# Gate and up projections as seven block products instead of eight, and rotation passes moved in attention, in one transformer layer on eight cores

## The chip, the cores and the metric

The kernel runs on the 8 cores of one Trainium2 chip. It is compared by its time in microseconds of the device, which is that of the slowest of the 8 cores. All cores run the same program on their own rows and do not talk to each other. Times are medians over runs; spans and stretches are from one profiled execution.

## The reference

One transformer layer in two steps, on x of shape (4, 2048, 2048):

```python
x = x + attn(layernorm(x))    # 16 query heads and 4 key/value heads of 128, rotation of q and k, causal
x = x + ffn(layernorm(x))

def ffn(x):                   # 5632 hidden, 2048 model; wq are integers 0..255, zero point 128
    gate = silu(x @ ((wq_gate - 128) * s_gate[:, None]).T)
    up   =      x @ ((wq_up   - 128) * s_up[:, None]).T
    return (gate * up) @ ((wq_down - 128) * s_down[:, None]).T
```

## The kernel before

Each core owns 1024 of a batch's 2048 rows, as 8 tiles of 128, and holds keys and values for all 2048 rows. Two cores share a batch. Matrices are bf16 (the DMA converts integers and f32 on the way), sums are f32 in the 8 PSUM banks of 512 columns. Every engine has its list of work written out by hand, in order, with semaphores; an engine that waits holds all that is behind it. SyncE's queue loads x, tables and residual and writes the output; GpSimd's queue loads the weights.

*Start (`stage_a`).* VectorE takes the statistics of an x tile, ScalarE normalizes it (`apply_x`), TensorE transposes it and ScalarE evicts the transposed tile (`evict_xt`, L574). Keys of a chunk of four tiles need all its evictions, and values need the four w_v pieces (L344). In `evict_xt`, tile 4 was normalized behind the evictions of tile 2 and so ahead of those of tile 3.

*Attention.* 16 heads of 12 units. In a unit TensorE does the scores of one unit (L392), the weighted sum and the row sums of the unit two back (L414, L422, L425), and a block of the next head's queries (L363). ScalarE takes the exponentials (L626), VectorE masks or adds (L785, L791). For the next head, VectorE also rotates the queries in four passes for each half of 512 tokens (`part_q` 0 to 3: L693, L695, L698, L703), takes the maximum of the squared norms of each half (`max_q`, L754), which TensorE sums with ones (`norms_q`, L377, into the one bank 7, the odd half behind the even half's maximum), and with ScalarE's help a bias for the exponential (`bias_q`, L766). In its order of work, passes 1 and 2 of the second half stand in unit 9, the even maximum at the start of unit 10, pass 3 in unit 10, the odd maximum at the start of unit 11.

*Projection.* 32 groups of 16 matmuls (`project`, L460), residual added by VectorE (L840), statistics, layernorm by ScalarE (L646), transposes (L475) and evictions (L650) into x2T. After the projection the last tile's transposes stand behind the first 32 matmuls of gate and up.

*Gate and up.* 44 chunks of 128 hidden columns. For each of gate and up: a weight tile of 128x2048 (eight buffers), dequantized by VectorE (L829, minus 128), then 32 matmuls of 128x512 (L492) into two banks; ScalarE's Silu on the gate (L659), VectorE's product with the up (L859) into the bf16 tile guT. TensorE works two chunks ahead in the other four banks:

```python
for hc in range(1, HCN):
    for w in range(2):
        e.wait_ge(deq_done, 2 * hc + w + 1)
        if hc >= 2:
            e.wait_ge((silu_done, gu_done)[w], hc - 1)
        ffn_in(hc, w, (0, 1), True)
```

*Down.* 1408 matmuls (L523) in four quarters of 512 columns, weights dequantized by VectorE (L852), outputs scaled and added to the residual (L879, L883).

Of the kernel before, what the change touches and what calls it, by code (L numbers as in the profile page):

```python
# [14 lines left out]
NT = 16  # L15
# [65 lines left out]

def build():
# [25 lines left out]
    mask = nc.alloc_sbuf_tensor("s_mask", [128, 256], BF16)  # L108
# [7 lines left out]
    epsv = nc.alloc_sbuf_tensor("s_epsv", [128, 1], F32)  # L116
    sgt = nc.alloc_sbuf_tensor("s_sgt", [128, HCN], F32)
# [5 lines left out]
    def at(name, off_kb, shape, dtype):  # L123
# [22 lines left out]
    wo = [at(f"a_wo{h}", 4 * h, [128, M], BF16) for h in range(HEADS)]  # L146
    x2T = at("c_x2T", 112, [128, MCN * 1024], BF16)
# [19 lines left out]
    def bankb(b):  # L167
# [32 lines left out]
    def sync(y):  # L200
# [35 lines left out]
        y.wait_ge(t2_mm, 2 * OWN)  # L236
        y.dma_start(sdb.ap(), bass.AP(dsd.tensor, 0, [[0, 128], [1, M]])).then_inc(sd_in, 16)
        y.wait_ge(x2n_done, OWN)
        y.wait_ge(r_out[0], 16 * OWN // 2)
        y.wait_ge(r_out[1], 16 * OWN // 2)  # L240
        for t in range(OWN):
            y.dma_start(rsl[t].ap(), drbuf[t * 128:(t + 1) * 128, 0:512]).then_inc(rs_in[t], 16)
# [11 lines left out]
    def gpsimd(q):  # L254
        q.wait_ge(x_in[1], 16)
        q.dma_start(wk[0].ap(), dwk[0]).then_inc(wk_in[0], 16)
        q.wait_ge(x_in[3], 16)
        for g in range(1, G):
            q.dma_start(wk[g].ap(), dwk[g]).then_inc(wk_in[g], 16)
        q.wait_ge(x_in[1], 32)  # L260
        for i in range(4):
            q.dma_start(wv[i].ap(), dwv[i]).then_inc(wv_in[i], 16)
# [21 lines left out]
        for i in range(2 * HCN):  # L284
            if i == 4:
                q.wait_ge(o_done, 2 * HEADS)
                q.wait_ge(xln_done, NT)
            if i >= 8:
                q.wait_ge((g_mm, u_mm)[i % 2], (i - 8) // 2 + 1)
            q.dma_start(wt[i % 8].ap(), dwgu[i]).then_inc(wt_in[i % 8], 16)  # L290
        q.wait_ge(r_done, 4 * OWN)
        for i in range(4 * NGRP):
            if i >= 5:
                j = i - 5
                if j % NGRP >= NGRP - 2:
                    q.wait_ge(dt_mm, (j // NGRP + 1) * OWN)
                else:
                    q.wait_ge(d_mm, (j // NGRP) * (NGRP - 2) + j % NGRP + 1)
            q.dma_start(wd[i % 5].ap(), dwd[i]).then_inc(wd_in[i % 5], 16)

    def tensor(e):
# [185 lines left out]
        def ffn_in(hc, w, pieces, signal):  # L487

            b0 = (4 if hc % 2 else 0) + 2 * w
            for mc in range(MCN):  # L490
                for p in pieces:
                    mm = e.matmul(bank(b0 + p), wt[(2 * hc + w) % 8].ap()[:, mc * 128:(mc + 1) * 128],  # L492
                                  x2T.ap()[:, mc * 1024 + p * 512:mc * 1024 + (p + 1) * 512],
                                  start=(mc == 0), stop=(mc == MCN - 1))
            if signal:
                mm.then_inc((g_mm, u_mm)[w], 1)

        e.wait_ge(deq_done, 2)
        e.wait_ge(r_done, 4 * OWN - 1)
        e.wait_ge(t2_ev, 8)  # L500
        ffn_in(0, 0, (0,), False)
        ffn_in(0, 1, (0,), False)
        transpose_x2(OWN - 1)
        e.wait_ge(r_done, 4 * OWN)
        e.wait_ge(t2_ev, 2 * OWN)
        ffn_in(0, 0, (1,), True)
        ffn_in(0, 1, (1,), True)
        for hc in range(1, HCN):
            for w in range(2):
                e.wait_ge(deq_done, 2 * hc + w + 1)  # L510
                if hc >= 2:
                    e.wait_ge((silu_done, gu_done)[w], hc - 1)
                ffn_in(hc, w, (0, 1), True)

        def down(mc4, hcg, hh, t):
            i, hc = mc4 * NGRP + hcg, 4 * hcg + hh
            if hcg == 0 and hh == 0:
                if mc4:
                    e.wait_ge(sc_done, (mc4 - 1) * OWN + t + 1)
                elif t == 0:  # L520
                    e.wait_ge(silu_done, HCN)
                    e.wait_ge(gu_done, HCN)
            return e.matmul(bank(t), guT[hc].ap()[:, t * 128:(t + 1) * 128],  # L523
                            wd[i % 5].ap()[:, hh * 512:(hh + 1) * 512],
                            start=(hc == 0), stop=(hc == HCN - 1))
# [20 lines left out]
    def scalar(s):  # L546
        s.preload_act_table_set("natural_log_exp_and_others")
        s.wait_ge(eps_done, 1)
# [21 lines left out]
        def evict_xt(t):  # L570
# [84 lines left out]
        for hc in range(HCN):  # L655
            s.wait_ge(g_mm, hc + 1)
            if hc >= 2:
                s.wait_ge(gu_done, hc - 1)
            s.activation(gsil[hc % 2].ap(), bank(4 if hc % 2 else 0, 2), AF.Silu,  # L659
                         scale=sgt.ap()[:, hc:hc + 1]).then_inc(silu_done, 1)  # L660

    def vector(v):
        v.memset(epsv.ap(), EPS).then_inc(eps_done, 1)

# [135 lines left out]
        for U in range(NU + 2):  # L800
# [7 lines left out]
            if h + 1 < HEADS:  # L808
# [4 lines left out]
                elif u == 5:  # L813
                    part_q(2, a)
                elif u == 6:
                    part_q(3, a)
                elif u == 8:
                    part_q(0, b)
                elif u == 9:
                    part_q(1, b)  # L820
                    part_q(2, b)
                elif u == 10:
                    part_q(3, b)
                elif u == 11:
# [29 lines left out]

        v.wait_ge(sc_in, 32)
        for hc in range(HCN):
            v.wait_ge(u_mm, hc + 1)
            v.wait_ge(silu_done, hc + 1)
            v.scalar_tensor_tensor(guT[hc].ap(), bank(6 if hc % 2 else 2, 2),  # L859
                                   sut.ap()[:, hc:hc + 1], gsil[hc % 2].ap(), ALU.mult,  # L860
                                   ALU.mult).then_inc(gu_done, 1)
            if hc >= 2 and hc + 2 < HCN:
                dequantize(2 * (hc + 2))
                dequantize(2 * (hc + 2) + 1)
            if hc == HCN - 2:
                down_dequantize(0)
                down_dequantize(1)

        v.wait_ge(sd_in, 16)
        for mc4 in range(4):  # L870
# [3 lines left out]
            for t in range(OWN):  # L874
# [4 lines left out]
                v.tensor_tensor(ost[t].ap(), bank(t), sdb.ap()[:, mc4 * 512:(mc4 + 1) * 512],  # L879
# [99 lines left out]
```

## Time and profile before

| | |
|---|---|
| median of 3 runs | 1561.3 us (1560.12 to 1563.65) |
| profiled execution, its time | 1565.94 us |
| its span, slowest core (5) | 1564.3 us; all cores 1550.5 to 1564.3 us |
| granted TensorE clock, by core | 0.990 to 0.997 |
| TensorE busy | 1474.0 us, 94% |
| VectorE, ScalarE, GpSimd busy | 524.2, 411.5, 125.1 us |
| gate and up, matmuls L492 | 2816, 608.1 us busy |
| down, matmuls L523 | 1408, 308.1 us busy |

The page of the profile has busy times per engine, the chain of work that ended last, and the costliest groups of instructions. A group's idle time is what the engine stood still just before it, with what released it. A matmul's length in the rows (379 ns) is longer than its distance to the next (216 ns), since matmuls are pipelined. The granted clock is a share of 2.4 GHz; 0.50 is 1.2 GHz.

### The profile page before, as it was taken

How to read it: one execution, taken by the hardware profiler on the slowest of the kernel's cores; microseconds unless marked ns; L12 is line 12 of the kernel's file. 1: busy time of each engine (PE TensorE's matmuls, PEld its weight loads, DVE VectorE, ACT ScalarE, POOL GpSimd, SP SyncE). 2: the span in 40 equal slices, each digit the busy share in tenths (PEclk: the TensorE clock that was granted, in tenths of full speed). 3: DMA queues.
4: the chain of work that ended last, by engine and by line, in shares of the span. 5: the costliest groups of instructions: out<-in, count | busy, mean ns of one | idle time of the engine just before them, and what ended most of it. 6: DMA issues, size and time to landing. Idle time of an engine off the chain costs nothing.

```text
span 1564.3 us, 19685 instructions; the slowest of 8 cores (1550.5 to 1564.3 us)
## 1 busy us (share of the span) xinstructions
PE 1474.0 (94%) x7280; PEld 691.1 (44%) x7280; DVE 524.2 (34%) x915; ACT 411.5 (26%) x542; POOL 125.1 (8%) x208
## 2 busy tenths in 40 slices
PE   1799988898888999999999999999999999999998
PEld 1344444444444444444444444444444444444443
DVE  3865455555556334211111111111111113131313
ACT  5764266676666332300000000000000000000000
POOL 0000011111111000000000000000001000000000
PEclk9999999999999999999999999999999999999999
DMA  9922132223202953554444444454446135767662
GB/s 248 262 87 41 27 55 54 37 47 55 55 14 31 206 178 125 154 89 76 73 81 76 73 81 75 74 81 74 75 81 100 22 63 126 133 132 126 128 128 67
DMA packets 40123, 145.09 MB, mean 93 GB/s; under 512 B 4960, under 2 KB 5088, under 8 KB 35808
## 3 DMA queue, kind: packets, MB, share of 16 engines
q0 software_dynamic: 24768, 90.19, 34.8%
q1 hardware_dynamic: 15264, 53.66, 10.8%
q8 instruction: 61, 1.00, 0.3%
q14 instruction: 30, 0.25, 0.1%
HBM read 217.23 MB, written 16.78 MB: 150 GB/s over the span
## 4 chain that ended last, share of the span: by engine, by line
PE 88%; DMA 4%; DVE 3%; ACT 2%; issue 2%; SPq 0%; DVEq 0%; POOL 0%; ACTq 0%; POOLq 0%
PE ps L492 39%; PE ps L523 20%; PE ps L460 7%; PE ps L363 7%; PE ps L344 3%; PE ps L414 3%; PE ps L392 3%; PE ps L329 3%; DMA a_xst<-x_kv 2%; PE ps L425 2%; DMA a_wv<-w_v 2%; ACT a_PT L626 2%; DVE s_qmx L754 1%; DVE a_t L698 1%; DVE a_t L695 1%
## 5 line engine op out<-in xcount | busy, mean ns | idle before, releaser
L492 PE MATMUL ps<-c_x2T,d_wt 128*128 128x512 bf16 x2816 | 608.1, 379 | 1.7 <-ACT c_x2T L650 1.7
L492 PEld LDWEIGHTS ps<-c_x2T,d_wt 128*128 128x128 bf16 x2816 | 275.5, 98 | 333.9 <-issue 1.9
L523 PE MATMUL ps<-e_wd,d_gu 128*128 128x512 bf16 x1408 | 308.1, 383 | 1.6 <-DVE d_gu L859 1.6
L859 DVE SCALAR_TENSOR_TENSOR d_gu<-ps,s_sut,d_gsil 128x1024 bf16<-128x1024 f32 x44 | 56.5, 1284 | 502.8 <-PE ps L492 502.8
L523 PEld LDWEIGHTS ps<-e_wd,d_gu 128*128 128x128 bf16 x1408 | 138.7, 99 | 171.0 <-issue 15.0
L659 ACT ACTIVATE d_gsil<-ps,s_sgt 128x1024 f32<-128x1024 f32 x44 | 49.0, 1114 | 545.2 <-PE ps L492 545.2
L626 ACT ACTIVATE a_PT<-ps,s_nbq 128x1024 bf16<-128x1024 f32 x192 | 169.6, 901 | 81.3 <-PE ps L392 70.3
L363 PE MATMUL ps<-a_xlT,a_wq 128*128 128x512 bf16 x512 | 131.5, 382 | 0.5 <-DVE s_qmx L754 0.5
L460 PE MATMUL ps<-a_wo,a_oT 128*128 128x512 bf16 x512 | 114.9, 386 | 0.0
L290 POOL DMA_DIRECT2D d_wt<-w_gu x88 | 46.9, 536 | 648.7 <-PE ps L492 621.8
L852 DVE TENSOR_SCALAR e_wd<-e_wd 128x2048 bf16<-128x2048 bf16 x44 | 30.2, 692 | 200.5 <-DMA e_wd<-w_d 200.5
L392 PE MATMUL ps<-a_qT,a_KT 128*128 128x512 bf16 (+3 forms) x384 | 94.6, 328 | 2.5 <-ACT a_PT L626 2.5
L414 PE MATMUL ps<-a_PT,a_VT 128*128 128x512 bf16 (+3 forms) x384 | 94.6, 328 | 0.5 <-DVE a_PT L785 0.5
L460 PEld LDWEIGHTS ps<-a_wo,a_oT 128*128 128x128 bf16 x512 | 50.5, 99 | 61.0 <-issue 9.7
L329 PE MATMUL ps<-a_xlT,a_wk 128*128 128x512 bf16 x256 | 61.0, 394 | 11.3 <-ACT a_xlT L574 9.4
L363 PEld LDWEIGHTS ps<-a_xlT,a_wq 128*128 128x128 bf16 x512 | 48.1, 98 | 51.5 <-issue 6.3
L344 PE MATMUL ps<-a_wv,a_xlT 128*128 128x512 bf16 x256 | 58.9, 383 | 5.8 <-DMA a_wv<-w_v 5.8
L272 POOL TENSOR_TENSOR a_sqq<-a_qraw 128x512 bf16<-128x512 f32 x32 | 33.2, 1037 | 311.7 <-ACT a_qraw L600 311.7
L785 DVE TENSOR_TENSOR a_PT<-a_PT,s_mask 128x256 bf16<-128x256 bf16 x128 | 37.2, 291 | 58.5 <-ACT a_PT L626 56.7
L829 DVE TENSOR_SCALAR d_wt<-d_wt 128x2048 bf16<-128x2048 bf16 x88 | 56.6, 685 | 0.0
L425 PE MATMUL ps<-a_PT,s_ones 128*128 128x512 bf16 (+3 forms) x256 | 55.8, 300 | 0.0
L392 PEld LDWEIGHTS ps<-a_qT,a_KT 128*128 128x128 bf16 x384 | 36.1, 98 | 44.3 <-issue 8.6
(66 smaller groups left out, 826.4 us busy)
## 6 DMA issues: line engine op xcount, KB each, us to landing
d_wt<-w_gu POOLq DMA_DIRECT2D x88, 512.0 KB, 5.2
e_wd<-w_d POOLq DMA_DIRECT2D x44, 512.0 KB, 5.3
a_xst<-x_kv SPq DMA_DIRECT2D x16, 1024.0 KB, 14.1
a_wq<-w_q POOLq DMA_DIRECT2D x16, 512.0 KB, 5.3
a_wo<-w_o POOLq DMA_DIRECT2D x16, 512.0 KB, 7.3
c_xo<-x_kv SPq DMA_DIRECT2D x8, 1024.0 KB, 7.6
r_buf<-c_rt SPq DMA_DIRECT2D x8, 1024.0 KB, 4.7
e_rsl<-r_buf SPq DMA_DIRECT2D x32, 256.0 KB, 7.2
```

Source lines behind the costliest of these rows:

```text
L329: mm = e.matmul(bank(2 + i % 2), wk[g].ap()[:, mc * 128:(mc + 1) * 128], xlT[c].ap()[:, mc * 512:(mc + 1) * 512], start=(mc == 0), stop=(m ...
L344: mm = e.matmul(bank(4 + t % 2), xlT[c].ap()[:, mc * 512 + j * 128:mc * 512 + (j + 1) * 128], wv[mc // 4].ap()[:, (mc % 4) * 512:(mc % 4 + ...
L363: mm = e.matmul(bank(7), wq[h % 3].ap()[:, mc * 128:(mc + 1) * 128], xlT[c].ap()[:, mc * 512:(mc + 1) * 512], start=(mc == 0), stop=(mc == ...
L392: mm = e.matmul(bank(2 * (U % 2) + j)[:, c0:512], KT.ap()[:, g * T + j * 1024 + kp * 128: g * T + j * 1024 + (kp + 1) * 128], qT[h % 2].ap ...
L414: e.matmul(bank(4 + half)[:, c0:512], VT.ap()[:, (8 * j + kp) * 512 + g * 128:(8 * j + kp) * 512 + (g + 1) * 128], PT[U % 4].ap()[:, j * 5 ...
L425: mm = e.matmul(bank(6)[:, c0:512], ones.ap(), PT[U % 4].ap()[:, j * 512 + c0:(j + 1) * 512], start=(first and j == 0), stop=(last and j = ...
L460: mm = e.matmul(bank(n % 6), oT.ap()[:, h * 1024 + k * 128:h * 1024 + (k + 1) * 128], wo[h].ap()[:, p * 512:(p + 1) * 512], start=(h == 0) ...
L492: mm = e.matmul(bank(b0 + p), wt[(2 * hc + w) % 8].ap()[:, mc * 128:(mc + 1) * 128], x2T.ap()[:, mc * 1024 + p * 512:mc * 1024 + (p + 1) * ...
L523: return e.matmul(bank(t), guT[hc].ap()[:, t * 128:(t + 1) * 128], wd[i % 5].ap()[:, hh * 512:(hh + 1) * 512], start=(hc == 0), stop=(hc = ...
L626: s.activation(PT[U % 4].ap().rearrange("p (j q) -> p j q", j=2)[:, :, c0:512], bank(2 * (U % 2), 2).rearrange("p (j q) -> p j q", j=2)[:, ...
L829: v.tensor_scalar(wt[i % 8].ap(), wt[i % 8].ap(), -128.0, None, ALU.add).then_inc(deq_done, 1)
L859: v.scalar_tensor_tensor(guT[hc].ap(), bank(6 if hc % 2 else 2, 2), sut.ap()[:, hc:hc + 1], gsil[hc % 2].ap(), ALU.mult, ALU.mult).then_in ...
```

## The change

Gate and up are computed in 44 sets. A set holds the gate or the up weights of two chunks of 128 hidden columns: even sets gate, odd sets up. The weights are a 2x2 matrix of blocks (two chunks by two halves of 1024 of the contraction), the inputs another (two halves of the contraction by two halves of 512 tokens). The four block results come from seven products of 8 matmuls instead of eight, in the order PLACE = 2, 5, 1, 4, 3, 7, 6, each into its own bank, banks in rotation (`m_bank`).

For this, five sums or differences of weight blocks (`weight_piece`, 128x1024 bf16) are made by VectorE for each set, and five of input blocks once for each tile pair (`x_sums`). The zero point is now taken off by ScalarE (`dequantize`, two passes of 128x2048 a set). ScalarE evicts products 2 and 5 (`keep`); VectorE makes eight f32 sums a set. ScalarE applies Silu to the gate's four blocks in even sets, VectorE makes the four gated products in odd sets (`gated`). Weight tiles have three buffers (`wset`). VectorE makes the weight sums of set q+1 between the sums of set q (`spare`); TensorE begins a set when all five are there.

In attention, passes 1 and 2 of the second half leave unit 9: pass 1 goes to the end of unit 11, ahead of `bias_q`, and passes 2 and 3 to units 0 and 1 of the next head. At the start, tile 4 is normalized behind the evictions of tile 3, and the first two w_v loads wait for x tile 6 instead of 7. The down projection's first weight loads, and the loads of the column scales and the residual, wait for the last sets; its banks are reordered (DBANK); some tiles have other places.

```diff
@@ gpsimd, weight loads
+        for i in range(NSET):
+            if i == 1:
+                q.wait_ge(ao_mm, NPC)
+            if i >= 3:
+                q.wait_ge(m_mm[6], i - 2)
+            for r in range(2):
+                q.dma_start(wset[i % 3].ap()[:, r * 2048:(r + 1) * 2048],
+                            dwgu[2 * (2 * (i // 2) + r) + i % 2]).then_inc(ws_in[i % 3], 16)
@@ sync
-        y.wait_ge(t2_mm, 2 * OWN)
+        y.wait_ge(m_mm[6], NSET)
         y.dma_start(sdb.ap(), bass.AP(dsd.tensor, 0, [[0, 128], [1, M]])).then_inc(sd_in, 16)
@@ tensor
+        def product(q, k):
+            n, w0 = PLACE.index(k), WSTART[k]
+            if n and q:
+                e.wait_ge((s2_done, s5_done, t1_done, c21_done, c12_done, c11_done)[n - 1], q)
+            elif q >= 2:
+                e.wait_ge(c22_done, q - 1)
+            for c in range(8):
+                mm = e.matmul(bank(m_bank(q, k)), wset[q % 3].ap()[:, w0 + c * 128:w0 + (c + 1) * 128],
+                              moving[k](c), start=(c == 0), stop=(c == 7))
+            mm.then_inc(m_mm[k], 1)
+        product(0, 2)
+        transpose_x2(OWN - 1)
+        e.wait_ge(t2_ev, 2 * OWN)
...
+        for q in range(1, NSET):
+            e.wait_ge(ws_done, 5 * (q + 1))
+            for k in PLACE:
+                product(q, k)
@@ scalar
-            if t < 3:
+            if t < 2:
                 apply_x(t + 2)
-            elif 4 <= t < NT - 1:
+            elif 3 <= t < NT - 1:
                 apply_x(t + 1)
...
+        for q in range(NSET):
+            if q + 1 < NSET:
+                dequantize(q + 1, 0)
+            keep(q, 2, 0, f_done, s2_done)
+            keep(q, 5, 1, h_done, s5_done)
+            if q + 1 < NSET:
+                dequantize(q + 1, 1)
+            if q % 2 == 0:
+                s.wait_ge(c21_done, q + 1)
+                silu(q // 2, 0, 1)
...
@@ vector
-                elif u == 9:
-                    part_q(1, b)
-                    part_q(2, b)
-                elif u == 10:
-                    part_q(3, b)
                 elif u == 11:
+                    part_q(1, b)
                     bias_q(h + 1)
+            if u < 2 and 1 <= h < HEADS:
+                part_q(2 + u, 2 * h + 1)
...
+        def spare(q, *steps):
+            for i in steps:
+                if q + 1 < NSET:
+                    weight_piece(q + 1, i)
+                elif i < 2:
+                    down_dequantize(i)
...
+        for q in range(NSET):
+            v.wait_ge(m_mm[1], q + 1)
+            v.wait_ge(s2_done, q + 1)
+            v.tensor_tensor(t, m[1], cs[0].ap(), ALU.subtract).then_inc(t1_done, 1)
+            v.wait_ge(t1_done, q + 1)
+            v.wait_ge(s5_done, q + 1)
+            v.tensor_tensor(t, t, cs[1].ap(), ALU.subtract).then_inc(e_done, 1)
+            spare(q, 0)
+            v.wait_ge(m_mm[4], q + 1)
+            v.tensor_tensor(cs[0].ap(), cs[0].ap(), m[4], ALU.add).then_inc(c21_done, 1)
+            v.wait_ge(m_mm[3], q + 1)
+            v.tensor_tensor(cs[1].ap(), cs[1].ap(), m[3], ALU.add).then_inc(c12_done, 1)
+            spare(q, 1)
+            v.tensor_tensor(cs[2].ap(), cs[0].ap(), t, ALU.add).then_inc(f_done, 1)
+            v.tensor_tensor(cs[3].ap(), cs[1].ap(), t, ALU.add).then_inc(h_done, 1)
+            spare(q, 2)
+            if up:
+                gated(q, 0, c21_done, 1)
+                gated(q, 1, c12_done, 0)
+            v.wait_ge(m_mm[7], q + 1)
+            v.tensor_tensor(cs[2].ap(), cs[2].ap(), m[7], ALU.add).then_inc(c11_done, 1)
+            spare(q, 3)
+            v.wait_ge(m_mm[6], q + 1)
+            v.tensor_tensor(cs[3].ap(), cs[3].ap(), m[6], ALU.add).then_inc(c22_done, 1)
+            spare(q, 4)
+            if up:
+                gated(q, 2, c11_done, 0)
+                gated(q, 3, c22_done, 1)
```

## Rows read from the trace of the kernel before

**Rows 1.** the page: span, busy time of each engine, chain that ended last
```profile
span 1564.3 us, 19685 instructions; the slowest of 8 cores (1550.5 to 1564.3 us)
PE 1474.0 (94%) x7280; PEld 691.1 (44%) x7280; DVE 524.2 (34%) x915; ACT 411.5 (26%) x542; POOL 125.1 (8%) x208
PE 88%; DMA 4%; DVE 3%; ACT 2%; issue 2%; SPq 0%; DVEq 0%; POOL 0%; ACTq 0%; POOLq 0%
```

**Rows 2.** stretches: us, busy us of each engine (x instructions), granted clock, DMA share, GB/s
```profile
519.60:639.60 120.00, 120.00 (x626) 57.09 (x624) 49.90 (x83) 34.92 (x44) 2.12 (x4) 0.97 0.54 160
649.20:1250.30 601.10, 600.99 (x2784) 272.25 (x2784) 104.51 (x125) 50.12 (x45) 45.50 (x85) 1.00 0.47 80
```

**Rows 3.** waits of TensorE: us in total, times, longest
```profile
PE ps L377 <- DVE s_qmx L754: 34.8, 15, 2.3
PE ps L329 <- ACT a_xlT L574: 9.4, 1, 9.4
PE ps L344 <- DMA a_wv<-w_v: 5.8, 2, 4.9
```

**Rows 4.** timeline of VectorE in unit 9 of a head: start, length
```profile
373.50 0.69 DVE L695 TENSOR_TENSOR a_t<-a_qraw,a_sin 64x512 f32<-64x512 f32 x1
374.93 0.69 DVE L754 TENSOR_REDUCE s_qmx<-ps 128x1 f32<-128x512 f32 x1
```

**Rows 5.** timeline of TensorE behind it, idle time before in brackets
```profile
375.77 0.38 PE L377 MATMUL ps<-a_sqq,s_ones 128*128 128x512 bf16 x1 [2.32 <-DVE s_qmx L754]
```

**Rows 6.** stretches behind two of the 15 holes, columns as before
```profile
333.90:337.30 3.40, 3.40 (x10) 1.22 (x8) 1.11 (x5) 2.23 (x4) 0.00 (x0) 0.50 1.00 200
356.00:360.00 4.00, 4.00 (x23) 1.96 (x21) 1.72 (x6) 3.31 (x6) 0.00 (x0) 1.00 0.64 126
```

**Rows 7.** TensorE at the first values, and the stretch that follows
```profile
80.06 1.44 PE L344 MATMUL ps<-a_wv,a_xlT 128*128 128x512 bf16 x3 [4.90 <-DMA a_wv<-w_v]
...
80.00:84.00 4.00, 3.94 (x10) 1.50 (x11) 0.00 (x0) 0.59 (x1) 0.00 (x0) 0.50 0.36 143
```

**Rows 8.** groups by line and shape: busy us, mean ns, idle before
```profile
L879 DVE TENSOR_TENSOR e_ost<-ps,e_sdb 128x512 f32<-128x512 f32 x32 | 22.1, 691 | 33.3 <-PE ps L523 33.3
L785 DVE TENSOR_TENSOR a_PT<-a_PT,s_mask 128x256 bf16<-128x256 bf16 x128 | 37.2, 291 | 58.5 <-ACT a_PT L626 56.7
L791 DVE TENSOR_TENSOR a_psm<-a_PT 128x512 bf16<-128x512 bf16 x64 | 27.0, 422 | 60.0 <-ACT a_PT L626 33.6 <-PE ps L425 25.3
L859 DVE SCALAR_TENSOR_TENSOR d_gu<-ps,s_sut,d_gsil 128x1024 bf16<-128x1024 f32 x44 | 56.5, 1284 | 502.8 <-PE ps L492 502.8
L646 ACT ACTIVATE c_x2n<-c_rt,s_rst 128x2048 bf16<-128x2048 f32 x8 | 16.7, 2094 | 1.1
L659 ACT ACTIVATE d_gsil<-ps,s_sgt 128x1024 f32<-128x1024 f32 x44 | 49.0, 1114 | 545.2 <-PE ps L492 545.2
```

**Rows 9.** timeline of VectorE in the down projection
```profile
1329.42 0.69 DVE L879 TENSOR_TENSOR e_ost<-ps,e_sdb 128x512 f32<-128x512 f32 x1 [0.61 <-PE ps L523]
1330.22 0.69 DVE L883 TENSOR_TENSOR e_ost<-e_ost,e_rsl 128x512 f32<-128x512 f32 x1
1330.83 0.69 DVE L852 TENSOR_SCALAR e_wd<-e_wd 128x2048 bf16<-128x2048 bf16 x1
```

**Rows 10.** timeline from gate and up to the down projection
```profile
1246.79 3.40 PE L492 MATMUL ps<-c_x2T,d_wt 128*128 128x512 bf16 x15
...
1250.36 1.28 DVE L859 SCALAR_TENSOR_TENSOR d_gu<-ps,s_sut,d_gsil 128x1024 bf16<-128x1024 f32 x1 [11.33 <-PE ps L492]
...
1251.79 1.46 PE L523 MATMUL ps<-e_wd,d_gu 128*128 128x512 bf16 x6 [1.61 <-DVE d_gu L859]
```

**Rows 11.** timeline around the last layernorm, ScalarE and TensorE
```profile
643.07 2.09 ACT L646 ACTIVATE c_x2n<-c_rt,s_rst 128x2048 bf16<-128x2048 f32 x1
...
646.37 1.06 PE L475 MATMUL ps<-s_ident,c_x2n 128*128 128x128 bf16 x16
649.15 1.02 PE L492 MATMUL ps<-c_x2T,d_wt 128*128 128x512 bf16 x4 [1.72 <-ACT c_x2T L650]
```

More of the change, by code:

```diff
@@ L283, in gpsimd @@
             q.dma_start(wo[h].ap(), dwo[h]).then_inc(wo_in1, 16)
[L284 to L291, printed above, removed]
+        q.wait_ge(o_done, 2 * HEADS)
+        q.wait_ge(xln_done, NT)
+        for i in range(NSET):
[6 more added lines that the diff above has]
+                            dwgu[2 * (2 * (i // 2) + r) + i % 2]).then_inc(ws_in[i % 3], 16)
         for i in range(4 * NGRP):
@@ L485, in tensor @@
             project(k, 3)
[L487 to L496, printed above, removed]
@@ L500, in tensor @@
+        e.wait_ge(ws_done, 5)
+        e.wait_ge(r_done, 27)
         e.wait_ge(t2_ev, 8)
-        ffn_in(0, 0, (0,), False)
-        ffn_in(0, 1, (0,), False)
+        product(0, 2)
         transpose_x2(OWN - 1)
+        e.wait_ge(t2_ev, 2 * OWN)
         e.wait_ge(r_done, 4 * OWN)
[L505 to L513, printed above, removed]
+        product(0, 5)
@@ L515, in down @@
+        e.wait_ge(xs_done, 16)
+        product(0, 1)
+        e.wait_ge(xs_done, 18)
+        product(0, 4)
+        e.wait_ge(xs_done, 20)
+        for k in (3, 7, 6):
+            product(0, k)
+        for q in range(1, NSET):
+            e.wait_ge(ws_done, 5 * (q + 1))
+            for k in PLACE:
+                product(q, k)
         def down(mc4, hcg, hh, t):
@@ L520, in down @@
                 elif t == 0:
-                    e.wait_ge(silu_done, HCN)
-                    e.wait_ge(gu_done, HCN)
-            return e.matmul(bank(t), guT[hc].ap()[:, t * 128:(t + 1) * 128],
+                    e.wait_ge(gu_done, 2 * HCN - 4)
+                    e.wait_ge(c22_done, NSET - 1)
+                elif t < 8:
+                    e.wait_ge((t1_done, s2_done, c21_done, s5_done, c12_done, c11_done,
+                               c22_done)[t - 1], NSET)
+            elif mc4 == 0 and hcg == NGRP - 2 and hh == 0 and t == 0:
+                e.wait_ge(gu_done, 2 * HCN)
+            return e.matmul(bank(DBANK[t]), guT[hc].ap()[:, t * 128:(t + 1) * 128],
                             wd[i % 5].ap()[:, hh * 512:(hh + 1) * 512],
@@ L639, in scalar, with dequantize @@
                 bound_q(h + 1)
+        def dequantize(q, i):
+            if i == 0:
+                s.wait_ge(ws_in[q % 3], 32 * (q // 3 + 1))
+            half = wset[q % 3].ap()[:, i * 2048:(i + 1) * 2048]
+            s.activation(half, half, AF.Identity, bias=zpv.ap()).then_inc(wz_done, 1)
         for k in range(OWN):
+            if k == 4:
+                dequantize(0, 0)
+                dequantize(0, 1)
             scale_and_offset(k, bn2_step, rs2_step)
@@ L654, in scalar, with silu, keep @@
         s.wait_ge(sc_in, 32)
[L655 to L660, printed above, removed]
+        def silu(p, i, row):
+            if p:
+                s.wait_ge(gu_done, 4 * (p - 1) + i + 1)
+            s.activation(gsil[i].ap(), cs[i].ap(), AF.Silu,
+                         scale=sgt.ap()[:, 2 * p + row:2 * p + row + 1]).then_inc(silu_done, 1)
+        def keep(q, k, i, readers, done):
+            s.wait_ge(m_mm[k], q + 1)
+            if q:
+                s.wait_ge(readers, q)
+            if q % 2:
+                s.wait_ge(silu_done, 4 * (q // 2) + i + 1)
+            elif q:
+                s.wait_ge(gu_done, 4 * (q // 2 - 1) + i + 1)
+            s.copy(cs[i].ap(), bank(m_bank(q, k))).then_inc(done, 1)
+        for q in range(NSET):
[6 more added lines that the diff above has]
+            if q % 2 == 0:
+                if q == 0:
+                    s.wait_ge(r_out[1], 16 * OWN // 2)
+                s.wait_ge(c21_done, q + 1)
+                silu(q // 2, 0, 1)
+                s.wait_ge(c12_done, q + 1)
+                silu(q // 2, 1, 0)
+                s.wait_ge(c11_done, q + 1)
+                silu(q // 2, 2, 0)
+                s.wait_ge(c22_done, q + 1)
+                silu(q // 2, 3, 1)
     def vector(v):
         v.memset(epsv.ap(), EPS).then_inc(eps_done, 1)
+        v.memset(zpv.ap(), -128.0).then_inc(eps_done, 1)
         def stats(src, t, i, bn):
@@ L845, in vector @@
             aggregate(k, bn2_step)
-            if k >= 4:
-                dequantize(2 * (k - 4))
-                dequantize(2 * (k - 4) + 1)
+            if k == 4:
+                for i in range(5):
+                    weight_piece(0, i)
+            elif k > 4:
+                x_sums(k - 5)
+        x_sums(3)
         def down_dequantize(i):
@@ new lines, in gated, with free_sum @@
+        def gated(q, i, done, row):
+            p = q // 2
+            hc = 2 * p + row
+            col = 512 * (i in (1, 3))
+            v.wait_ge(silu_done, 4 * p + i + 1)
+            v.wait_ge(done, q + 1)
+            v.scalar_tensor_tensor(guT[hc].ap()[:, col:col + 512], cs[i].ap(),
+                                   sut.ap()[:, hc:hc + 1], gsil[i].ap(), ALU.mult,
+                                   ALU.mult).then_inc(gu_done, 1)
+        def free_sum(q, i):
+            if q % 2:
+                v.wait_ge(silu_done, 4 * (q // 2) + i + 1)
+            elif q:
+                v.wait_ge(gu_done, 4 * (q // 2 - 1) + i + 1)
@@ L878, in vector @@
                     v.wait_ge(o_out[t], 16 * mc4)
[L879 removed]
+                v.tensor_tensor(ost[t].ap(), bank(DBANK[t]), sdb.ap()[:, mc4 * 512:(mc4 + 1) * 512],
                                 ALU.mult).then_inc(sc_done, 1)
```

114 lines of the change are left out of this document (79 added, 35 removed).

## The prediction

> **What bounds the kernel now.** First the page: the eight cores' spans lie within 14 us, so one core stands for all; TensorE is busy for 94% of the span and carries 88% of the chain that ended last, VectorE is busy for 34% [rows 1]. Then the stretches: in gate and up, 649.2 to 1250.3 us, TensorE is busy 601.0 of 601.1 us with 2784 matmuls, so 0.2159 us each, at clock 1.00, and VectorE for 104.5 us [rows 2]. A matmul less there is worth its 0.2159 us as long as nothing else becomes late. Last the waits of TensorE, for the holes that are there: 15 times 2.3 us for the maxima L754, 9.4 us for the first evictions L574, 5.8 us for w_v [rows 3].
>
> **The attention edit.** In unit 9 of a head VectorE runs two rotation passes, the first at 373.50, and only then the even maximum at 374.93 [rows 4], whose end releases TensorE's L377 at 375.77, after 2.32 us of waiting [rows 5]. Without the passes the maximum can start at 373.50: 1.43 us earlier in 15 heads, **-21.5 us**; 0.9 us of each hole stays. Of the moved passes one lands ahead of the bias (L766), which comes some 0.5 us later after its exponential; the other two go into units 0 and 1 of the next head, whose second half is read from unit 4 on. The matmul that needs the exponential behind the bias comes two units later, so I cost these at nothing; without that cover it is 0.5 x 15 = 7.5 us at most. Two of this core's 15 holes were followed by 3.4 us at half the granted clock (1.2 of 2.4 GHz), of which the first stands in the rows, the other 13 by none, as at 356 us [rows 6]. Half a clock for 3.4 us costs 1.7 us. Holes of 0.9 us should not do that: **-3.4 us**.
>
> **The start.** The evictions of tile 3 no longer wait behind tile 4's layernorm, so the first keys start earlier. But the first values wait for w_v all the same, up to 80.06 us [rows 7]. What counts is when its last piece lands, and its loads are issued one x tile earlier in a queue that is full. I take **-3 us**, bounds 0 and -5.8, the whole wait [rows 3].
>
> **Gate and up.** Seven products of 8 matmuls for a set of 64: 44 x 8 = 352 fewer, 76.0 us, if TensorE stayed the bound. In the code it does not. TensorE begins set q when all five weight sums of q are there; VectorE makes the fifth of them (`spare(q-1, 4)`) behind its wait for the last product of set q-1. And VectorE's own list starts with the third product of a set. So a set is serial: three products, then VectorE's whole list, then the next set.
>
> Prices. A two-input f32 operation of 128x512 is 0.69 us, from PSUM too; a bf16 one 0.422 for 512 elements and 0.291 for 256, so 0.684 for the 1024 of a weight sum [rows 8]. A gated product of 128x512 lies between half of L859's 1.284 and all of it; the f32 row at 0.69 is nearest, I take 0.72. VectorE starts the next operation before the last has ended when it needs no result of it: 0.61 us after the start (1330.22 to 1330.83); if it needs it, 0.80 (1329.42 to 1330.22) [rows 9]. The last of the 15 matmuls from 1246.79 starts at 1249.81 and its reader at 1250.36, so 0.34 after its slot of 0.216 is over; from VectorE's end, 1251.64, to TensorE's start it is 0.15 [rows 10].
>
> One set, its first matmul at 0, products 1.727 us each. First sum at 5.18 + 0.34 = 5.52; the second needs it, 6.32; weight sum 6.93; third sum 7.54; the fourth needs product five, 8.64 + 0.34 = 8.98; then steps of 0.61: weight sum 9.59, sums 10.20 and 10.81, weight sum 11.42, sum 12.03, weight sum 12.64, sum 13.25, last weight sum 13.86, ended 14.54, TensorE goes on at **14.69**. In an odd set two gated products, 0.64 a step, come before the seventh sum: **15.97**. The other two fall in the next set's idle start. TensorE's work is 12.09, so it waits 2.60 and 3.88 us. A pair of sets costs 30.66 us; its 128 matmuls cost 27.64 now.
>
> ScalarE is not late: two zero point passes (2.09 us by the nearest row, L646), two evictions and in even sets four Silu, each below L659's 1.11 for twice the size [rows 8], are 10.9 us at most. The weights are as many bytes in more time.
>
> The first set: now TensorE has 32 matmuls under the last layernorm, after the change 8. The layernorm ends at 643.07 + 2.09 = 645.16, so the transposes start at 645.3 instead of 646.37 and the next product at 648.1 instead of 649.15 [rows 11]. The fifth product ends four products later at 655.0, and by the list above (0.34 + 5.71) set 1 starts at 661.1. Then 21 pairs, 643.9, bring set 43 to 1305.0; 12.09 us later, at 1317.1, the down projection begins at once (its first bank and chunks are ready), now at 1251.79 [rows 10]: **+65.3 us**. The down projection is as before; column scales and residual are loaded behind the last product, with 13.8 us (64 matmuls) until a weight dequantized behind that wait is read; hidden. Set 0's weight passes and the token sums (five of 0.68 us a tile) lie under the projection, where VectorE is busy 49.9 and ScalarE 34.9 of 120 us [rows 2]; uncovered, 3.5 us a tile.
>
> **The clock.** There are 43 new holes, 22 of 2.6 and 21 of 3.9 us. A hole of 2.32 us was followed by the lower level in 2 of 15 cases [rows 6], the hole of 4.90 us before 80.06 by 0.50 over the next 4 us [rows 7]. Such a stretch costs 1.7 us ahead of the first sum, where nothing hides it. Bounds: 2 in 15, 43 x 0.133 x 1.7 = 9.7 us; every hole, 73.1. The long holes are nearest to the 4.90, the short ones to the 2.32 but beyond it: I take all 21 and half of the 22, 32 x 1.7 = **+54.4 us**.
>
> The Trainium skill, TensorE: Matmul & The Clock Gate, section "A second HAM failure mode: psum-queue depth-cycling", says that small idle times between groups of matmuls can make the clock swing between its levels, paid again at each burst. By it the sum lies near its upper bound; the trace shows it at 2 holes of 15.
>
> **Sum.** -21.5 - 3.4 - 3 + 65.3 + 54.4 = +91.8 us. The profiled execution took 1565.94 us, 4.6 above the median; on the median 1561.3 that is **1653 us**, slower by 5.9%.
>
> **Rivals.**
> (a) The clock holds as well as in attention: 1653 - 45 = 1608. For it 13 of 15 holes; against it, the new ones are longer.
> (b) It drops at every hole: 1653 + 19 = 1672.
> (c) Attention's holes don't close, as the later bias takes their place: 1653 + 25 = 1678. Against it the two units between.
> (d) VectorE's operations don't overlap: steps of 0.69, so 0.08 more on 8 steps of an even and 10 of an odd set, 1.44 a pair: +30, 1683. Against it the row at 1330.83 [rows 9]. The Trainium skill, VectorE: DVE Perf Modes, section "The DRAIN you can't avoid", says that the next operation does not start until the pipe is empty; by it this case holds, and the trace disagrees for operations that wait for nothing.
> (e) The other side: VectorE keeps ahead, TensorE never waits between sets: 1561.3 - 76 - 28 = 1457. It needs the fifth weight sum ended by 12.09 - 0.15 us, where I have 14.54. The change breaks even where a set costs 13.82 + 28/44 = 14.46 us on average, clock included; mine is 15.33 without it. For it speaks the load: 20.8 us of VectorE's operations in a pair for 24.2 of TensorE's. Against it the order of the waits.
>
> **Chances.** Forecast 0.55, (a) 0.15, (b) 0.14, (c) 0.04, (d) 0.06, (e) 0.06. The range 1603 to 1687 goes from (a) with the whole wait for w_v gone to (d) with a little more. Within 0.2% (3 us, about what a measurement can tell from no change) no case ends, only errors that meet: 0.01; faster 0.06, slower 0.93.
>
> **What would show it.** From the first product to the down projection some 730 us; in it waits of TensorE for VectorE's last weight sum, 43 times, 2.6 and 3.9 us in turn; a granted clock near 0.93 there; L377's waits near 0.9 us; VectorE idle until the third product in even sets. I am wrong if the holes between sets are missing or short, if VectorE's steps are far from 0.61, or if the clock reads 1.00 through the stage.

## The result, and the profile after

The changed kernel takes 1677.12 us in the median, the kernel before 1562.47 us: the ratio is 1.0737, with a 95% interval from 1.0716 to 1.0758. That is slower, and inside the range given. The forecast was 1653 us; rival (b), the clock lowered at every hole, at 1672 us, is the case that came. The measured time is 24 us above the forecast. Some executions of every kernel take longer, at a lower granted clock on four of the cores; the medians count them in, the ratios and intervals leave them out.

The page of the kernel after (slowest core 7): span, busy times, TensorE and its granted clock in 40 slices, the chain that ended last. It answers to [rows 1].

```profile
span 1674.4 us, 21313 instructions; the slowest of 8 cores (1665.9 to 1674.4 us)
PE 1468.9 (88%) x6928; PEld 670.5 (40%) x6928; DVE 841.6 (50%) x1464; ACT 641.4 (38%) x762; POOL 125.2 (7%) x208
...
PEclk9899999999999999898989899898989899999999
...
PE 73%; DVE 11%; issue 9%; DMA 3%; ACT 2%; DVEq 1%; SPq 0%; ACTq 0%
```

TensorE is busy as long as before, 1468.9 us against 1474.0, with 352 matmuls less: some of them ran at half clock. Its share of the chain fell from 88% to 73%, and VectorE's rose from 3% to 11%. VectorE's busy time rose from 524.2 to 841.6 us. In the middle of the span the clock reads 8 in about every other slice, where it read 9 in every slice before.

TensorE's waits (us in total, times, longest), to [rows 3], and two stretches, attention and gate and up, to [rows 2]:

```profile
PE ps L536 <- DVE d_ws L926: 134.4, 43, 3.9
...
PE ps L347 <- DVE s_kmx L800: 14.6, 3, 11.2
PE ps L407 <- DVE s_qmx L846: 11.5, 15, 0.8
```

```profile
191.70:496.60 304.90, 288.53 (x1599) 145.29 (x1598) 185.20 (x406) 223.18 (x317) 46.00 (x58) 1.00 0.28 50
613.40:1366.00 752.60, 612.68 (x2481) 257.36 (x2480) 417.00 (x667) 284.27 (x269) 48.04 (x91) 0.90 0.36 65
```

The 15 waits for the maxima shrank from 34.8 to 11.5 us. In their place are 43 waits for the weight sums (L926), 134.4 us, and three for the key maxima at the start (L347), 14.6 us in all, one of them 11.2. Gate and up (first product to down projection) went from 612.3 us, the same on each of the eight cores within 0.1, to 752.6 (752.2 to 753.2), at a mean clock of 0.90.

| stretch, median of the 8 cores | before | after | forecast of the difference |
|---|---|---|---|
| start, to the first scores | 186.4 | 186.1 | -3 |
| attention | 330.3 | 305.0 | -24.9 |
| projection | 118.5 | 116.7 | 0 |
| gate and up | 612.3 | 752.6 | +119.7 |
| down projection, to its last matmul | 305.3 | 303.7 | 0 |

The differences add to +111 us on the median core; the measured times, which go by the slowest core, are 114.65 us apart. The start alone takes 183 to 192 us from core to core, before and after, so its row says nothing of a few us.

Here are two sets on TensorE, an odd one from 669.54 on and an even one from 687.27 on (start, length of the group, idle before). The short hole stands behind an even set, so at the head of an odd one; the long hole stands behind an odd set:

```profile
669.54 5.30 PE L536 MATMUL ps<-c_x2T,d_ws 128*128 128x512 bf16 x16 [2.47 <-DVE d_ws L926]
674.68 1.89 PE L536 MATMUL ps<-d_xs,d_ws 128*128 128x512 bf16 x8
676.40 3.62 PE L536 MATMUL ps<-c_x2T,d_ws 128*128 128x512 bf16 x16
...
687.27 5.30 PE L536 MATMUL ps<-c_x2T,d_ws 128*128 128x512 bf16 x16 [3.79 <-DVE d_ws L926]
...
703.67 1.63 PE L536 MATMUL ps<-c_x2T,d_ws 128*128 128x512 bf16 x5 [2.47 <-DVE d_ws L926]
```

The sets are what the forecast laid out: 2.47 us of idle time and 3.79 by turns, which with the 0.16 us that a matmul's length reaches past its slot are 2.63 and 3.95 us of waiting, where 2.60 and 3.88 were said. But the first 16 matmuls take 5.30 us from each hole on, instead of 3.62. The stretch at the head of the even set and the rest of it (columns as in [rows 2]):

```profile
687.30:690.70 3.40, 3.40 (x9) 1.21 (x10) 1.04 (x2) 0.00 (x0) 0.00 (x0) 0.50 1.05 211
690.70:703.60 12.90, 10.50 (x49) 4.58 (x47) 8.08 (x13) 5.87 (x8) 1.05 (x2) 1.00 0.09 8
```

3.4 us at 0.50, then 1.00. And this stands behind short holes as well as long ones: of the 43 holes between sets all but one are followed by such a stretch, on each of the eight cores. The one that is not is the first, between sets 0 and 1, 2.36 to 2.95 us long.

VectorE in the same even set, to [rows 9] (the two gated products at 686.93 are the last of the odd set before):

```profile
686.93 1.41 DVE L988 SCALAR_TENSOR_TENSOR d_gu<-d_cs,s_sut,d_gsil 128x512 bf16<-128x512 f32 x2
694.54 0.69 DVE L1008 TENSOR_TENSOR d_ed<-ps,d_cs 128x512 f32<-128x512 f32 x1 [6.20 <-PE ps L536]
695.40 0.69 DVE L1011 TENSOR_TENSOR d_ed<-d_ed,d_cs 128x512 f32<-128x512 f32 x1 [0.17 <-DVE d_ed L1008]
696.01 0.68 DVE L926 TENSOR_TENSOR d_ws<-d_ws 128x1024 bf16<-128x1024 bf16 x1
696.62 0.68 DVE L1014 TENSOR_TENSOR d_cs<-d_cs,ps 128x512 f32<-128x512 f32 x1
697.92 0.69 DVE L1017 TENSOR_TENSOR d_cs<-d_cs,ps 128x512 f32<-128x512 f32 x1 [0.63 <-PE ps L536]
698.53 0.69 DVE L926 TENSOR_TENSOR d_ws<-d_ws 128x1024 bf16<-128x1024 bf16 x1
...
702.14 0.68 DVE L1035 TENSOR_TENSOR d_cs<-d_cs,ps 128x512 f32<-128x512 f32 x1
702.73 0.69 DVE L926 TENSOR_TENSOR d_ws<-d_ws 128x1024 bf16<-128x1024 bf16 x1
```

The slot of product 1 is over at 694.13, 1.7 us late, since the matmuls before ran in part at half clock. VectorE's first sum begins 0.41 us later, at 694.54. It is 0.86 us to the sum that needs the first one's result, where 0.80 was taken; then come steps of 0.60, and a wait for product 3 before 697.92. The last weight sum starts at 702.73 and ends at 703.42; TensorE goes on at 703.67, 0.25 us later, where 0.15 was taken. The prices by line, to [rows 8]:

```profile
L926 DVE TENSOR_TENSOR d_ws<-d_ws 128x1024 bf16<-128x1024 bf16 x220 | 150.3, 685 | 0.0
L988 DVE SCALAR_TENSOR_TENSOR d_gu<-d_cs,s_sut,d_gsil 128x512 bf16<-128x512 f32 x88 | 61.9, 745 | 0.0
```

0.685 for a weight sum (0.684 was said), 0.745 for a gated product (0.72).

### The profile page after: what moved, and what is told of

Read it like the earlier page. It is cut to its first block, busy times and chain, and to the rows that moved or that the text cites. A ratio compares the mean times of both kernels' runs of the same rounds, so it can differ in the third digit from the quotient of the medians.

```text
span 1674.4 us, 21313 instructions; the slowest of 8 cores (1665.9 to 1674.4 us)
## 1 busy us (share of the span) xinstructions
PE 1468.9 (88%) x6928; PEld 670.5 (40%) x6928; DVE 841.6 (50%) x1464; ACT 641.4 (38%) x762; POOL 125.2 (7%) x208
## 4 chain that ended last, share of the span: by engine, by line
PE 73%; DVE 11%; issue 9%; DMA 3%; ACT 2%; DVEq 1%; SPq 0%; ACTq 0%
PE ps L536 27%; PE ps L573 18%; PE ps L490 7%; PE ps L393 7%; DMA a_xst<-x_kv 3%; PE ps L374 3%; DVE d_ws L926 3%; PE ps L444 3%; PE ps L422 3%; PE ps L359 2%; PE ps L455 2%; DVE d_cs L1035 2%; ACT a_PT L676 1%; DVE d_gu L988 1%; DVE d_cs L1031 1%
## 5 line engine op out<-in xcount | busy, mean ns | idle before, releaser
L536 PE MATMUL ps<-c_x2T,d_ws 128*128 128x512 bf16 x1408 | 390.3, 440 | 135.9 <-DVE d_ws L926 134.4
L536 PEld LDWEIGHTS ps<-c_x2T,d_ws 128*128 128x128 bf16 x1408 | 152.3, 110 | 365.9 <-issue 250.6
L536 PE MATMUL ps<-d_xs,d_ws 128*128 128x512 bf16 x1056 | 242.3, 379 | 0.0
L732 ACT COPY d_cs<-ps 128x512 f32<-128x512 f32 x88 | 51.5, 586 | 333.6 <-PE ps L536 333.4
L696 ACT ACTIVATE d_ws<-d_ws,s_zpv 128x2048 bf16<-128x2048 bf16 x88 | 173.6, 1997 | 2.8 <-DMA d_ws<-w_gu 2.8
L536 PEld LDWEIGHTS ps<-d_xs,d_ws 128*128 128x128 bf16 x1056 | 103.5, 98 | 124.8 <-issue 0.5
L926 DVE TENSOR_TENSOR d_ws<-d_ws 128x1024 bf16<-128x1024 bf16 x220 | 150.3, 685 | 0.0
L720 ACT ACTIVATE d_gsil<-d_cs,s_sgt 128x512 f32<-128x512 f32 x88 | 63.5, 722 | 120.1 <-DVE d_cs L1031 50.3
L318 POOL DMA_DIRECT2D d_ws<-w_gu x88 | 46.5, 533 | 793.0 <-PE ps L536 657.0
L988 DVE SCALAR_TENSOR_TENSOR d_gu<-d_cs,s_sut,d_gsil 128x512 bf16<-128x512 f32 x88 | 61.9, 745 | 0.0
```

The costliest lines, as they stand in the source:

```text
L536: mm = e.matmul(bank(m_bank(q, k)), wset[q % 3].ap()[:, w0 + c * 128:w0 + (c + 1) * 128], moving[k](c), start=(c == 0), stop=(c == 7))
L696: s.activation(half, half, AF.Identity, bias=zpv.ap()).then_inc(wz_done, 1)
L720: s.activation(gsil[i].ap(), cs[i].ap(), AF.Silu, scale=sgt.ap()[:, 2 * p + row:2 * p + row + 1]).then_inc(silu_done, 1)
L926: v.tensor_tensor(w[:, dst:dst + 1024], w[:, one:one + 1024], w[:, two:two + 1024], op).then_inc(ws_done, 1)
L988: v.scalar_tensor_tensor(guT[hc].ap()[:, col:col + 512], cs[i].ap(), sut.ap()[:, hc:hc + 1], gsil[i].ap(), ALU.mult, ALU.mult).then_inc(gu ...
```

## The experiments

**A wait by product.** The theory: a set is serial because all five weight sums are awaited at its start, not because VectorE has too much to do. Only where TensorE waits is changed; what is computed is not.

```diff
+        need = {2: 2, 5: 2, 1: 3, 4: 2, 3: 2, 7: 4, 6: 5}
         for q in range(1, NSET):
-            e.wait_ge(ws_done, 5 * (q + 1))
             for k in PLACE:
+                e.wait_ge(ws_done, 5 * q + need[k])
                 product(q, k)
```

> The changed kernel with one edit: TensorE no longer waits for all five weight sums at the start of a set, but before each product for the sums that it reads (products 2 and 5 for the first two, 1 for the third, 7 for the fourth, 6 for the fifth). Theory (a set is serial because the fifth sum is awaited at its start): the 43 holes of 2.6 and 3.9 us and the half-clock stretches behind them go, gate and up is 2464 matmuls of 0.2159 us plus the first set's start, about 545 us instead of 752, and the kernel takes about 1470 us, faster than the kernel before. Rival (VectorE's amount of work is the bound, 20.8 us of operations in a pair of sets and a chain that can't overlap with TensorE): holes of the same total move to other products, and the time stays within 20 us of 1677.

Measured: 1464.47 us, ratio to the kernel before 0.9372 (0.9356 to 0.9388). The theory holds and the rival falls. Gate and up of the slowest core, then TensorE at the seam between two sets (the group at 912.87 is products 2 and 5 of the next set), and VectorE in the same time:

```profile
613.40:1154.60 541.20, 535.43 (x2481) 242.54 (x2480) 416.88 (x667) 281.90 (x269) 48.04 (x91) 0.99 0.50 91
```

```profile
909.42 3.62 PE L536 MATMUL ps<-d_xs,d_ws 128*128 128x512 bf16 x16
912.87 3.62 PE L536 MATMUL ps<-c_x2T,d_ws 128*128 128x512 bf16 x16
```

```profile
906.72 0.69 DVE L1009 TENSOR_TENSOR d_ed<-ps,d_cs 128x512 f32<-128x512 f32 x1 [3.56 <-PE ps L536]
...
915.89 0.68 DVE L927 TENSOR_TENSOR d_ws<-d_ws 128x1024 bf16<-128x1024 bf16 x1
916.49 1.41 DVE L989 SCALAR_TENSOR_TENSOR d_gu<-d_cs,s_sut,d_gsil 128x512 bf16<-128x512 f32 x2
918.46 0.69 DVE L1009 TENSOR_TENSOR d_ed<-ps,d_cs 128x512 f32<-128x512 f32 x1 [0.56 <-PE ps L536]
```

TensorE runs on without a hole, its clock at 0.99, and the stage takes 541.2 us. VectorE still does every sum, 416.9 us of operations in both kernels (417.0 in the changed one, from 613.4 to 1366.0), and now waits for TensorE before each first sum: 3.56 us before the one of an odd set, 0.56 before that of an even set, behind the two gated products. So it has room, though little of it behind odd sets.

**Filled holes.** The question is what the clock costs by itself. More work goes into the holes; the sets' own length is left as it is. The added matmuls' results are overwritten.

```diff
         for q in range(1, NSET):
+            if q >= 2:
+                e.wait_ge(c22_done, q - 1)
+            for i in range(11):
+                c = i % 8
+                e.matmul(bank(m_bank(q, 2)), ident.ap() if q >= 42 else
+                         wset[(q - 1) % 3].ap()[:, WSTART[2] + c * 128:WSTART[2] + (c + 1) * 128],
+                         moving[2](c), start=True, stop=True)
             e.wait_ge(ws_done, 5 * (q + 1))
```

> The changed kernel, with 11 matmuls more at the start of each set from 1 on, ahead of the wait for the weight sums, into the bank that the set's first product then overwrites; their result is used by nothing. They fill 2.38 us of each hole, so 0.25 and 1.6 us of idle time stay. 473 matmuls more. Theory (each hole is followed by a stretch at half the granted clock, which is the difference between 65 and 140 us that gate and up took more): the clock stays at 1.00, the sets keep their length of 14.7 and 16.0 us, and the kernel takes 43 x 1.7 = 73 us less, about 1604 us, although it does more. Rival (the half clock lies where it costs nothing, or VectorE is what is slow): 1677 us, or more where a matmul too many delays a set.

Measured: 1605.36 us, ratio to before 1.0271 (1.0251 to 1.0292). 473 matmuls more, and 72 us less than the changed kernel. The stage on the slowest core, and TensorE there at two seams (the added groups are of 11):

```profile
612.50:1294.80 682.30, 644.49 (x2955) 286.17 (x2954) 416.94 (x667) 284.18 (x269) 48.01 (x91) 0.99 0.39 72
```

```profile
695.50 2.54 PE L560 MATMUL ps<-c_x2T,d_ws 128*128 128x512 bf16 x11
698.14 3.61 PE L536 MATMUL ps<-c_x2T,d_ws 128*128 128x512 bf16 x16
...
710.22 2.54 PE L560 MATMUL ps<-c_x2T,d_ws 128*128 128x512 bf16 x11
714.18 3.61 PE L536 MATMUL ps<-c_x2T,d_ws 128*128 128x512 bf16 x16 [1.43 <-DVE d_ws L933]
```

The clock is 0.99 over the stage, the odd set from 698.14 to 714.18 is 16.04 us long (15.97 was said). On the median core the stage takes 682.4 us: 70.2 less than in the changed kernel, and 70.1 more than in the kernel before. So of the 140.3 us that gate and up lost, one half is VectorE's chain (net of the matmuls saved) and the other the clock: 70.2 us for 42 stretches is 1.67 us each.

**The fifth sum a step earlier.** The sets shrink by one step of VectorE, and the holes with them.

```diff
             spare(q, 3)
+            spare(q, 4)
             v.wait_ge(h_done, q + 1)
             v.wait_ge(m_mm[6], q + 1)
             v.tensor_tensor(cs[3].ap(), cs[3].ap(), m[6], ALU.add).then_inc(c22_done, 1)
-            spare(q, 4)
```

> The changed kernel with the fifth weight sum made ahead of the wait for product 6 instead of behind the sum that follows it: one step of 0.61 us earlier in each set. Theory on the price of the order: holes of 2.0 and 3.3 us, 42 x 0.61 = 26 us less. Theory on the clock: the long holes are still followed by half clock, the short ones of 2.0 us, shorter than those of 2.32 us that were in attention, hardly; so another 22 x 1.7 = 37 us less, and about 1614 us in all. Rival (any hole between sets lowers the clock): 26 us less alone, 1651 us. Rival (VectorE's length alone, the place of the wait plays no part): 1677 us.

Measured: 1617.22 us, ratio 1.0348 (1.0327 to 1.0368), 60 us less than the changed kernel, for one line of VectorE's order moved. TensorE's waits, the start of an even, an odd and an even set, and the stage (core 5):

```profile
PE ps L536 <- DVE d_ws L926: 109.3, 43, 3.3
```

```profile
682.73 5.30 PE L536 MATMUL ps<-c_x2T,d_ws 128*128 128x512 bf16 x16 [3.19 <-DVE d_ws L926]
698.53 3.61 PE L536 MATMUL ps<-c_x2T,d_ws 128*128 128x512 bf16 x16 [1.87 <-DVE d_ws L926]
713.98 1.44 PE L536 MATMUL ps<-c_x2T,d_ws 128*128 128x512 bf16 x3 [3.20 <-DVE d_ws L926]
```

```profile
612.10:1307.70 695.60, 580.79 (x2481) 249.17 (x2480) 416.94 (x667) 283.86 (x269) 48.02 (x91) 0.93 0.39 71
```

The holes are 3.19 and 1.87 us of idle time. Behind the long one the first 16 matmuls take 5.30 us, behind the short one 3.61, full clock. Over the eight cores all but 2 of the 168 long holes are followed by half clock, and 1 of some 176 short ones. On the median core the stage takes 695.2 us, 57.4 less than in the changed kernel. The time splits as the theory on the clock has it: 42 times 0.61 us of shorter sets are 26 us, and about 31 are left for the 21 stretches that went (at 1.67 us each they would be 35). The rival that any hole lowers the clock falls, and so does the one that the place of the wait plays no part.

**Attention alone.** The moved rotation passes on the kernel before (the diff of attention above, nothing else).

> The kernel before with the moved rotation passes alone. Theory (a maximum 1.43 us earlier in 15 heads, and no half clock behind the short holes): 25 us less, about 1537 us; TensorE's wait at its second norm sum 0.8 us instead of 2.3. Rival (the later bias holds up the exponential): less than half of it.

Measured: 1536.62 us, ratio 0.9829 (0.9810 to 0.9849), 27 us less. TensorE's wait for the maxima in it, and the kernel after in unit 9 of a head, VectorE and then TensorE, to [rows 4, 5]:

```profile
PE ps L377 <- DVE s_qmx L754: 11.5, 15, 0.8
```

```profile
360.95 0.69 DVE L785 TENSOR_TENSOR a_t<-a_qraw,a_cos 128x512 f32<-128x512 f32 x1
361.55 0.28 DVE L877 TENSOR_TENSOR a_PT<-a_PT,a_mask 128x256 bf16<-128x256 bf16 x1
361.75 0.69 DVE L846 TENSOR_REDUCE s_qmx<-ps 128x1 f32<-128x512 f32 x1
```

```profile
362.58 0.38 PE L407 MATMUL ps<-a_sqq,s_ones 128*128 128x512 bf16 x1 [0.77 <-DVE s_qmx L846]
```

The even maximum starts behind the mask, 0.80 us after the first pass, where it stood behind two passes more; TensorE's hole is 0.77 us instead of 2.32. No stretch at half clock is left in attention on any of the eight cores, in this kernel or in the changed one, where the kernel before has 17 in 120 such holes. The stretch from the first scores to the projection is 305.0 us against 330.3: 25.3 us less. The rival of the later bias falls.

**The start alone**, in two kernels made from the kernel before: the order of tile 4's layernorm, and with it the earlier w_v loads.

```diff
-            if t < 3:
+            if t < 2:
                 apply_x(t + 2)
-            elif 4 <= t < NT - 1:
+            elif 3 <= t < NT - 1:
                 apply_x(t + 1)
```

> The kernel before, with tile 4 normalized behind the evictions of tile 3 and nothing else. Theory (the start is set by the loads: what TensorE does earlier it waits for later, now behind VectorE's statistics of the next x tile): within 3 us of the kernel before, though the 9.4 us wait for the first evictions is gone. Rival (that wait was on the path): 5 to 8 us less.

> The kernel before with both edits of the start, tile 4's layernorm behind tile 3's evictions and the first two w_v loads one x tile earlier. Theory (the DMA engines are full until about 85 us, and each byte put ahead puts another behind): within 3 us of the kernel before; TensorE's wait for w_v goes and one for VectorE's key maxima comes, of 7 to 11 us. Rival of the prediction: 3 us less or more, up to 5.8.

Measured: 1562.83 us, ratio 1.0004 (0.9994 to 1.0013), and 1561.93 us, ratio 1.0000 (0.9990 to 1.0009). No difference. In the first kernel, on core 1, the wait for the first evictions fell from 8.4 to 3.2 us and the one for w_v grew from 4.0 to 7.4: what TensorE does earlier it waits for later. In the second kernel (core 1) TensorE's wait for the key maxima, and VectorE before and behind its own longest wait:

```profile
PE ps L317 <- DVE s_kmx L708: 12.3, 3, 9.0
```

```profile
58.13 0.68 DVE L708 TENSOR_REDUCE s_kmx<-ps 128x1 f32<-128x512 f32 x1
70.47 2.48 DVE L666 BATCH_NORM_STATS2 s_bn<-a_xst 128x6 f32<-128x512 f32 x4 [11.66 <-DMA a_xst<-x_kv]
...
76.44 0.68 DVE L708 TENSOR_REDUCE s_kmx<-ps 128x1 f32<-128x512 f32 x1
```

The waits for w_v and most of that for the first evictions are gone. Instead VectorE, in order, stands still for 11.66 us before the statistics of an x tile whose load comes later now (they begin at 70.47, and on the same core of the kernel before at 62.48, without a wait). The key maximum behind them (76.44) is what TensorE's L317 waits for, 12.3 us in all. The load queue is what the start goes by; what was moved ahead in it put an x tile behind.

**The fastest version with the old start.** The kernel with a wait by product, both edits of the start undone.

> The kernel with a wait by product, and with both edits of the start undone. Theory: within 3 us of the one with them, so about 1464 us. Rival (the start's edits do bring something): 3 to 6 us more.

Measured: 1464.02 us, ratio to before 0.9371 (0.9357 to 0.9385). The start's edits bring nothing here either.

**The start of gate and up filled.** In the kernel with a wait by product, TensorE idles 4.1 and 1.7 us around the last tile's transposes. `fill(n)` does n matmuls of product 2's operands into the bank of product 5 (its definition is left out here).

```diff
         product(0, 2)
+        e.wait_ge(r_done, 4 * OWN)
+        fill(16)
         transpose_x2(OWN - 1)
+        fill(6)
         e.wait_ge(t2_ev, 2 * OWN)
-        e.wait_ge(r_done, 4 * OWN)
         product(0, 5)
```

> The kernel with a wait by product, and with 22 matmuls more in the two holes around the last tile's transposes, into the bank that the second product then overwrites; nothing uses their result. Theory (the first hole is followed by a stretch at half clock, partly in the hole, that runs on into the first products): 2 to 3 us less, about 1462 us. Rival (the first set waits for ScalarE and the token sums anyway): no change.

Measured: only one of its times can be compared, 1462.22 us in the profiled execution, so there is no interval and no verdict. Its TensorE (core 1):

```profile
611.27 1.89 PE L536 MATMUL ps<-c_x2T,d_ws 128*128 128x512 bf16 x8
612.99 3.62 PE L549 MATMUL ps<-c_x2T,d_ws 128*128 128x512 bf16 x16
617.22 1.05 PE L505 MATMUL ps<-s_ident,c_x2n 128*128 128x128 bf16 x16 [0.61 <-ACT c_x2n L717]
619.99 1.89 PE L536 MATMUL ps<-c_x2T,d_ws 128*128 128x512 bf16 x8 [0.42 <-ACT c_x2T L721]
621.72 1.89 PE L536 MATMUL ps<-d_xs,d_ws 128*128 128x512 bf16 x8
623.44 1.89 PE L536 MATMUL ps<-c_x2T,d_ws 128*128 128x512 bf16 x8
```

Products 5 and 1 (619.99 and 621.72) take 1.73 us each from start to start, at full clock; in the kernel with a wait by product (core 3) they took 3.37 and 2.32. The stage is 539.6 us on the median core against 541.1 in the kernel with a wait by product, 1.5 us less, where 2 to 3 were expected. Whether that shows in the kernel's time stays open.

## Why the prediction was right, and where it missed

*Gate and up, sets.* Right in kind and nearly in size. The order of the waits makes a set serial, and undoing that order alone takes 213 us off, sets and clock together. The size was +65.3 us, measured without the clock +70.1. Of the 4.8 us, about 2 are the sets (without the clock a pair of them is 30.77 us instead of 30.66; the dependent step of 0.86 us, the gated product of 0.745 and TensorE's restart after 0.25 are each a little above what was taken), about 2 the first set, and the rest is not assigned: set 1 began 23.7 us after the first product, where 21.6 were said, because products 5 and 1 of the first set ran in part at half clock behind the hole of the layernorm, which I had not put into the sum. Filling that hole gave 1.5 us back, in one profiled execution.

*Gate and up, clock.* This is the term that was mis-sized: +54.4 us for 32 of 43 holes; measured all but one, 70.2 us. The price of a stretch was right (1.7, measured 1.67), the long holes too. The short ones were taken at one half, between the rows at 2.32 and 4.90 us; 21 of the 22 were followed by half clock. This is the larger part of the error: the change cost 22.9 us more than the 91.8 of the sum, and of these 15.8 are the clock, 4.8 the sets and 3 the start.

*Attention.* Right: -24.9 said, -25.3 measured, 0.8 us of each hole left (0.9 said), no half clock.

*The start.* Wrong: -3 said, 0 measured, within 1.6 us. The step that failed is "What counts is when its last piece lands". w_v did land earlier and the wait for it went, but an x tile landed later, and VectorE's in-order list carried that to TensorE by the key maxima. I had named the full queue and followed only one of its two ends.

*Projection and down.* Said to be as before; they took 1.8 and 1.6 us less. For the down projection this is no effect of the change. In the one profiled execution of the kernel before it took 303.7 us on cores 0 to 3 and 307.0 to 307.8 on cores 4 to 7, each of which had three stretches of 6 to 9 us at a granted clock of 0.81 in it; in the three kernels of the experiments that keep the old gate, up and down (attention alone, and the two of the start alone) it took 303.7 on all eight. The same three took 116.8 to 118.2 us for the projection, and the kernels with the sets 116.8 on every core, so up to 1 us of the 1.8 can be the change; what does it was not taken apart.

*The rivals.* (b) came. By the Trainium skill, TensorE: Matmul & The Clock Gate, section "A second HAM failure mode: psum-queue depth-cycling", idle times between groups of matmuls make the clock swing at a cost each time; in the changed kernel the trace agrees, at 42 holes of 43, and in attention it had agreed 17 times of 120. (a) and (c) did not come. (d) is refuted by VectorE's steps of 0.60 us, in which operations of 0.68 overlap. By the Trainium skill, VectorE: DVE Perf Modes, section "The DRAIN you can't avoid", the next operation does not start until the pipe is empty, but one that is not held starts earlier. I had read the first half alone and said that the trace disagrees; with the second half it agrees, for operations that wait for no result of the one before. (e) did not come, but its price was nearly right: with the fifth sum no longer awaited at the start, VectorE keeps ahead, and 1464 us stands where 1457 was worked out. Its break-even point, 14.46 us a set, was not tried. In one detail the forecast had the sets the wrong way round: it expected VectorE idle until the third product in even sets, but the two gated products left over from an odd set stand at the head of the even one (686.93).

## What to carry to other kernels

Work that is saved on the bound engine counts only if what prepares its next block is awaited where it is read: one wait for five results at the head of a block cost 213 us, a wait before each reader nothing. Lay out one block by hand, with the waits in their order, before counting busy times: both engines had room here, and yet each stood still for the other. A hole in TensorE's stream costs its own length and, from some length on, half a clock behind it; if it can't be closed, it is worth filling, or making shorter.

## What the runs showed of the hardware that was not expected

- Idle time before a matmul and the share of such holes that were followed by some 3.4 us at half the granted clock: 0.77 us, 0 of 120 (attention after); 1.43 us, none (filled holes); 1.87 us, 1 of some 176 over the eight cores (fifth sum earlier); 2.32 us, 17 of 120 (attention before); 2.47 us, 21 of 22 a core; 3.19 us, all but 2 of 168; 3.79 us, all. From 2.32 to 2.47 us the share goes from 1 in 7 to nearly all. The first stands in attention and the second in gate and up, and whether the place or the length makes the difference was not tried apart. Length alone does not settle it: the one hole between sets that was not followed is the first on each core, and on two cores it was longer than 2.47 us, 2.61 and 2.95.
- 473 matmuls that do nothing made a kernel 72 us faster.
